# Eighty transposed tiles of layer 0 kept in HBM for layers 2 and 3 of a four-layer graph network

### What is the reference?

```python
h = relu(layernorm(x)); x = x + L0(h)   # relu(D^-.5 (adj+I) D^-.5 (h W) + b)
h = relu(layernorm(x)); x = x + L1(h)   # softmax(leaky_relu(adj * (f1 + f2')) + mask) @ h
h = relu(layernorm(x)); x = x + L2(h)   # relu((D^-.5 (adj+I) D^-.5 h) W)
h = relu(layernorm(x)); x = x + L3(h)   # hyperbolic: h_mul, h_add,
                                        # exp_map(adj @ log_map(h)), h_mul, h_add
```

### What does the change do?

Ten quarters of layer 0 (80 tiles) are copied by ScalarE a second time, unrounded, from `TP` back over the piece in `ring` that they were turned from, and stored to a scratch tensor in HBM, four tiles (1 MB) with each of 20 stores from ScalarE's queue. Layers 2 and 3 load those quarters from the scratch tensor; their steps have no transposes, and `hi` and `lo` are made from `ring`. `TP` is not turned into again before the second copy is done, and a slot of `ring` with stored tiles is loaded again after its stores have landed. Layers 2 and 3 become one list of 512 steps; layer 3 begins with quarters 0 to 2 of blocks 0 and 1, then quarter 3 of both. The positions of the work after a block are computed anew, and its GpSimd chains shrink from 58 to 52 and from 42 to 39 counted operations.

```diff
+AT_LAG = 2
+STORED0 = [(0, 0), (0, 2), (6, 3), (5, 3), (4, 2), (4, 3), (3, 2), (2, 1), (2, 3), (1, 1)]
+STORED2 = []
+SEQ = ([(1, s, c) for s in range(BLOCKS) for c in range(QUARTERS)]
+       + [(2, s, c) for s in range(2) for c in range(QUARTERS - 1)] + [(2, s, QUARTERS - 1) for s in range(2)]
+       + [(2, s, c) for s in range(2, BLOCKS) for c in range(QUARTERS)])
+WORK = [(p, s, QT * c + i, q, is_natural(p, s, c)) for q, (p, s, c) in enumerate(SEQ) for i in range(QT)]
...
+        at_d = nc.dram_tensor("at_scratch", (BLOCKS, QUARTERS, P, R4, QCOLS), F32, kind="Internal").ap()
...
-        PER2 = 58
-        PER3 = 42
+        PER2 = 52
+        PER3 = 39
...
+            def unit_used(n):
+                if UNITS0[n] in STORED0:
+                    sp.wait_ge(at_stored[n % QUARTERS], 16 * STORED0_AFTER[n])
+                else:
+                    sp.wait_ge(turned, unit_end[n])
...
+                if is_natural(p, s, c):
+                    sp.dma_start(quarter[q % QUARTERS], adj_d[s * ROWS:(s + 1) * ROWS, c * QCOLS:(c + 1) * QCOLS]
+                                 .rearrange("(r p) m -> p r m", p=P)).then_inc(adj_in[q % QUARTERS], 16)
+                else:
+                    sp.dma_start(quarter[q % QUARTERS], at_d[s, c]).then_inc(adj_in[q % QUARTERS], 16)
...
+            def gcn_passes():
+                for n in range(len(WORK) + POST_STEPS):
+                    if n < len(WORK) and WORK[n][4]:
+                        turn(n)
+                    if 0 <= n - LAG < len(WORK):
+                        product(n - LAG)
+                    for g in range(2 * BLOCKS):
+                        stages(g, n - BASE[g])
...
+                if k >= BUFS and KEPT0[k - BUFS]:
+                    pe.wait_ge(at_kept, KEPT0_BEFORE[k - BUFS] + 1)
...
+            def keep_at0(k):
+                _, j, slot = slot_of0(k)
+                act.wait_ge(lo_done, k + 1)
+                act.activation(quarter[slot][:, :, j % QT * P:(j % QT + 1) * P],
+                               TP[k % BUFS][:, :].rearrange("p (r m) -> p r m", r=R4), ACT.Copy).then_inc(at_kept, 1)
+            def store_at0(k):
+                b, j, slot = slot_of0(k)
+                cols = slice((j % QT - 3) * P, (j % QT + 1) * P)
+                act.wait_ge(at_kept, KEPT0_BEFORE[k + 1])
+                act.dma_start(at_d[b, j // QT, :, :, cols], quarter[slot][:, :, cols]).then_inc(at_stored[slot], 16)
...
-            for k in range(RUN_START[BELOW], STEPS):
-                split_hi0(k)
+            for k in range(RUN_START[BELOW], STEPS + AT_LAG + 1):
+                if k < STEPS:
+                    split_hi0(k)
+                if k - AT_LAG < STEPS and KEPT0[k - AT_LAG]:
+                    keep_at0(k - AT_LAG)
+                m = k - AT_LAG - 1
+                if KEPT0[m] and slot_of0(m)[1] % R4 == R4 - 1:
+                    store_at0(m)
...
+            def split_lo(n):
+                _, _, j, q, natural = WORK[n]
+                if natural:
+                    src = TP[NATURAL_BEFORE[n] % BUFS][:, :].rearrange("p (r m) -> p r m", r=R4)
+                else:
+                    src = quarter[q % QUARTERS][:, :, j % QT * P:(j % QT + 1) * P]
```

More of the change, by code:

```diff
@@ L12 @@
 import itertools
+import math
 from contextlib import ExitStack
@@ L36 @@
 LAG = 3
+AT_LAG = 2
 BUFS = 4
 STEPS = BLOCKS * TILES
-TAKE_SUMS, WEIGH = 3, 5
-TURN_H, EMBED_H, TAKE_PQ2, LOGS2, DOT2, TANH2, MOBIUS2, LOGS2B, LATE2 = 18, 20, 22, 21, 24, 28, 33, 39, 49
-TAKE_PQ3, TANH3, W3, LOGS3, TANH3B, MOBIUS3 = 6, 11, 22, 15, 33, 39
 LN_EPS = 1e-5
@@ L65, with is_natural, at_step @@
     POST0.append(max(RUN_START[BELOW + _o + 1] - RUN_START[BELOW] + LAG + 4, POST0[-1] + POST0_STEPS if POST0 else 0))
+STORED0 = [(0, 0), (0, 2), (6, 3), (5, 3), (4, 2), (4, 3), (3, 2), (2, 1), (2, 3), (1, 1)]
+STORED2 = []
+KEPT0 = [r >= BELOW and (b, j // QT) in STORED0 for r, (b, j1, j2) in enumerate(RUNS) for j in range(j1, j2)]
+KEPT0_BEFORE = list(itertools.accumulate((int(k) for k in KEPT0), initial=0))
+SEQ = ([(1, s, c) for s in range(BLOCKS) for c in range(QUARTERS)]
+       + [(2, s, c) for s in range(2) for c in range(QUARTERS - 1)] + [(2, s, QUARTERS - 1) for s in range(2)]
+       + [(2, s, c) for s in range(2, BLOCKS) for c in range(QUARTERS)])
+def is_natural(p, s, c):
+    return (s, c) not in STORED0 and not (p == 2 and (s, c) in STORED2)
+WORK = [(p, s, QT * c + i, q, is_natural(p, s, c)) for q, (p, s, c) in enumerate(SEQ) for i in range(QT)]
+NATURAL_BEFORE = list(itertools.accumulate((int(u[4]) for u in WORK), initial=0))
+KEPT = [p == 1 and (s, j // QT) in STORED2 for p, s, j, _, _ in WORK]
+KEPT_BEFORE = list(itertools.accumulate((int(k) for k in KEPT), initial=0))
+LAST_OF = {(p, s): n for n, (p, s, _, _, _) in enumerate(WORK)}
+BASE = []
+for _g in range(2 * BLOCKS):
+    BASE.append(LAST_OF[(_g // BLOCKS + 1, _g % BLOCKS)] + 1)
+    if _g > BLOCKS:
+        BASE[_g] = max(BASE[_g], BASE[_g - 1] + 28)
+POST_STEPS = 2 * TILES
+def at_step(us, pace):
+    return math.ceil(us / pace)
+PACE2, PACE3 = 1.1, 1.05
+LOGS_US, LOG_MAP_US, MIX_US = 1.8, 7.2, 7.8
+TAKE_SUMS, WEIGH = LAG, LAG + 2
+TURN_H, EMBED_H, TAKE_PQ2, DOT2 = 18, 20, 22, 24
+_sq1 = TURN_H * PACE2 + 0.8
+LOGS2 = at_step(_sq1 + LOGS_US, PACE2)
+TANH2 = at_step(_sq1 + LOG_MAP_US + 2.2, PACE2)
+MOBIUS2 = at_step(_sq1 + LOG_MAP_US + MIX_US, PACE2)
+_sq3 = (MOBIUS2 + 4) * PACE2 + 0.8
+LOGS2B = at_step(_sq3 + LOGS_US, PACE2)
+LATE2 = at_step(_sq3 + LOG_MAP_US, PACE2)
+TAKE_PQ3 = 6
+_sq1 = (TAKE_PQ3 + 2) * PACE3 + 0.8
+TANH3 = at_step(_sq1 + 1.8, PACE3)
+LOGS3 = at_step(_sq1 + 4.0 + LOGS_US, PACE3)
+W3 = at_step(_sq1 + 4.4 + LOG_MAP_US, PACE3)
+_sq2 = (W3 + 5) * PACE3 + 0.8
+TANH3B = at_step(_sq2 + 1.8, PACE3)
+MOBIUS3 = at_step(_sq2 + MIX_US - 0.8, PACE3)
+assert max(LATE2, MOBIUS3) + 4 < POST_STEPS
 GROUPS = TILES // R4
@@ L148, in build @@
         th = sb("th", [P, R4])
-        nrm = sb("nrm", [P, R4])
         nrc = sb("nrc", [P, R4])
@@ L224, in build @@
         turned = sem("turned")
+        at_kept = sem("at_kept")
+        at_stored = [sem(f"at_stored{i}") for i in range(4)]
         hi_done = sem("hi_done")
@@ L270, in build, with slot_of0 @@
         stored = sem("stored")
+        at_d = nc.dram_tensor("at_scratch", (BLOCKS, QUARTERS, P, R4, QCOLS), F32, kind="Internal").ap()
         block = ctx.enter_context(nc.Block())
         ROWTILE_USES = BLOCKS + L0_USES
-        QUARTER_USES = [None,
-                        [ROWTILE_USES + TILES // 2] * 2 + [ROWTILE_USES] * 2,
-                        [ROWTILE_USES + BLOCKS + TILES // 2] * 2 + [ROWTILE_USES + BLOCKS] * 2]
+        uses = [ROWTILE_USES + TILES // 2] * 2 + [ROWTILE_USES] * 2
+        IN_AFTER = []
+        for q in range(len(SEQ)):
+            uses[q % QUARTERS] += 1
+            IN_AFTER.append(uses[q % QUARTERS])
+        uses = [0] * QUARTERS
+        STORED0_AFTER = []
+        for n, bc in enumerate(UNITS0):
+            uses[n % QUARTERS] += 2 if bc in STORED0 else 0
+            STORED0_AFTER.append(uses[n % QUARTERS])
+        STORED_AFTER = []
+        for q, (p, s, c) in enumerate(SEQ):
+            uses[q % QUARTERS] += 2 if p == 1 and (s, c) in STORED2 else 0
+            STORED_AFTER.append(uses[q % QUARTERS])
+        def slot_of0(k):
+            b, j = next((b, j1 + k - RUN_START[r]) for r, (b, j1, _) in enumerate(RUNS) if k < RUN_START[r + 1])
+            return b, j, UNITS0.index((b, j // QT)) % QUARTERS
         SUMS_DMAS, CONST_DMAS = 5, 8
-        PER2 = 58
-        PER3 = 42
+        PER2 = 52
+        PER3 = 39
         def tiles_of(t, s):
@@ L345, in load @@
                              .rearrange("(r p) m -> p r m", p=P)).then_inc(adj_in[c], 16)
[L347 to L356, removed]
             def quarter_used(s, c):
@@ L390, in _ @@
                 else:
-                    sp.wait_ge(turned, unit_end[n - QUARTERS])
+                    unit_used(n - QUARTERS)
                 first = max(b * ROWS - c * QCOLS, 0)
@@ L397, in _ @@
             for e in range(2):
-                sp.wait_ge(turned, unit_end[len(UNITS0) - QUARTERS + e])
+                unit_used(len(UNITS0) - QUARTERS + e)
                 sp.dma_start(ring[:, e, :], adj_d[e * P:(e + 1) * P, :]).then_inc(adj_in[e], 16)
@@ L410, in after_layer1, with slot_free @@
                     sp.wait_ge(et_turned, ESTEPS - GROUPS * (4 - c))
-            load_pass(STEPS, after_layer1)
-            load_pass(2 * STEPS, lambda c: sp.wait_ge(turned, 2 * STEPS - TILES + QT * (c + 1)))
+            def slot_free(q):
+                p, s, c = SEQ[q]
+                if p == 1 and (s, c) in STORED2:
+                    sp.wait_ge(at_stored[q % QUARTERS], 16 * STORED_AFTER[q])
+                elif is_natural(p, s, c):
+                    sp.wait_ge(turned, STEPS + NATURAL_BEFORE[(q + 1) * QT])
+                else:
+                    sp.wait_ge(lo_done, STEPS + (q + 1) * QT)
+            for q, (p, s, c) in enumerate(SEQ):
+                if q < QUARTERS:
```

(161 more changed lines are left out.)

### Where does the old version spend its time?

How to read it: one execution, slowest core, us unless ns; L and a number is a source line. 1 busy time by engine, 2 the same in 40 slices (tenths; PEclk the granted TensorE clock), 3 DMA queues, 4 the chain that set the end, 5 groups by cost and what they waited for, 6 DMA issues and landing times.

```text
span 1537.2 us, 24267 instructions
## 1 busy us (share of the span) xinstructions
PE 1365.8 (89%) x8966; PEld 1180.7 (77%) x8966; DVE 1179.0 (77%) x1993; ACT 1027.5 (67%) x1836; POOL 364.6 (24%) x959
## 2 busy tenths in 40 slices
PE   5368998999939999999999999999999699999991
PEld 3256777888829888888888888888888578888881
DVE  3888995687699999999997567777777556666662
ACT  3467776444559999999996456766666556666662
POOL 0101002000000110111011014445554524444445
PEclk9688998999969999999999999999999899999996
DMA  9998875655425444444445456555555436666630
GB/s 331 392 370 342 330 274 191 220 219 192 165 110 176 158 160 172 167 159 162 172 166 216 165 216 219 218 198 197 209 219 204 181 141 224 222 225 225 223 98 14
DMA packets 77270, 316.78 MB, mean 206 GB/s; under 512 B 3296, under 2 KB 12640, under 8 KB 73056
## 3 DMA queue, kind: packets, MB, share of 16 engines
q1 hardware_dynamic: 76432, 315.11, 55.7%
q10 hardware_dynamic: 720, 0.13, 0.1%
HBM read 313.13 MB, written 2.10 MB: 205 GB/s over the span
## 4 chain that ended last, share of the span: by engine, by line
PE 60%; DVE 27%; POOL 5%; DMA 3%; SPq 3%; issue 1%; ACT 1%; POOLq 0%; ACTq 0%
PE TP L457 14%; PE OT L477 8%; PE OT L479 8%; PE OT L478 8%; PE TP L557 7%; DVE ring L1211 5%; DVE ring L1201 5%; DVE R L1207 4%; PE OT L580 4%; PE OT L582 3%; PE OT L581 3%; DMA ring<-in_adj_dram 3%; DVE e_beside L1211 2%; DVE e_beside L1201 2%; POOL ps L1283 2%; SPq L344 1%
## 5 line engine op out<-in xcount | busy, mean ns | idle before, releaser
L1032 DVE TENSOR_TENSOR lo<-TP,hi 128x512 fp32r<-128x512 f32 x512 | 349.0, 688 | 211.4 <-ACT hi L736 208.7
L736 ACT ACTIVATE hi<-TP 128x512 fp32r<-128x512 f32 x512 | 302.2, 597 | 224.8 <-PE TP L457 223.8
L618 PE MATMUL OT<-H,ET 128*128 128x128 f32 x2048 | 291.5, 287 | 33.5 <-ACT ET L865 32.5
L457 PEld LDWEIGHTS TP<-idf,ring 128*128 128x128 f32 x2048 | 256.0, 141 | 68.0 <-issue 0.4
L457 PE MATMUL TP<-idf,ring 128*128 128x128 f32 x2048 | 307.0, 273 | 0.0
L618 PEld LDWEIGHTS OT<-H,ET 128*128 128x128 f32 x2048 | 258.5, 198 | 55.9 <-ACT ET L865 52.0
L697 ACT ACTIVATE hi<-TP 128x512 fp32r<-128x512 f32 x256 | 151.6, 597 | 147.9 <-PE TP L557 142.1
L990 DVE TENSOR_TENSOR lo<-TP,hi 128x512 fp32r<-128x512 f32 x256 | 172.4, 686 | 70.4 <-ACT hi L697 67.6
L557 PEld LDWEIGHTS TP<-idf,ring 128*128 128x128 f32 x1024 | 133.4, 146 | 61.6 <-DMA ring<-in_adj_dram 17.8
L557 PE MATMUL TP<-idf,ring 128*128 128x128 f32 x1024 | 159.6, 281 | 23.6 <-DMA ring<-in_adj_dram 23.6
L865 ACT ACTIVATE ET<-TP 128x512 f32<-128x512 f32 x256 | 143.4, 625 | 14.9 <-PE TP L603 14.8
(11 more groups left out here) (182 smaller groups left out, 2452.0 us busy)
## 6 DMA issues: line engine op xcount, KB each, us to landing
ring<-in_adj_dram SPq DMA_DIRECT2D x144, 2048.0 KB, 8.7
ring<-in_adj_dram SPq DMA_DIRECT2D x4, 1024.0 KB, 5.5
H<-in_L_gnn_inlayer_dram SPq DMA_DIRECT2D x2, 1024.0 KB, 8.3
e_beside<-in_L_gnn_inlayer_dram SPq DMA_DIRECT2D x2, 1024.0 KB, 12.9
out_dram<-X SPq DMA_DIRECT2D x8, 256.0 KB, 6.8
W<-in_L_gnn_W_dram ACTq DMA_DIRECT2D x1, 128.0 KB, 2.7
W<-in_L_gnn_W_dram SPq DMA_DIRECT2D x1, 64.0 KB, 12.3
W<-in_L_gnn_weight_dram SPq DMA_DIRECT2D x1, 64.0 KB, 11.6
```

What stands on the lines that cost most here:

```text
L457: mm = pe.transpose(TP[j % BUFS][:, r * P:(r + 1) * P], quarter[c][:, r, (j % QT) * P:(j % QT + 1) * P], idf[:, :])
L618: mm = pe.matmul(OT[i // R4][:, r * P:(r + 1) * P], ET[:, g % BUFS, k, :], H[:, g * R4 + k, :], start=(g == 0 and k == 0), stop=(g == GROU ...
L736: act.activation(hi[:, j % BUFS, :], TP[j % BUFS][:, :], ACT.Copy).then_inc(hi_done, 1)
L1032: dve.tensor_tensor(lo[:, j % BUFS, :], TP[j % BUFS][:, :], hi[:, j % BUFS, :].bitcast(F32), ALU.subtract).then_inc(lo_done, 1)
```

### What were the times without the change?

| | before |
|---|---|
| median of 3 runs | 1539.95 us (1536.84 to 1540.55) |
| profiled execution, its own time | 1538.97 us |
| its span in the trace | 1537.2 us |
| busy: PE, DVE, ACT, POOL | 89%, 77%, 67%, 24% |
| bytes read from HBM, written | 313.13 MB, 2.10 MB |
| chain of waits that ended last, by engine | PE 60%, DVE 27%, POOL 5%, DMA 3% |

### What did the forecast say?

TensorE was taken to bound layers 2 and 3, with VectorE setting the pace of steps without transposes. 1540 - 43 (ready steps) - 15 (boundary) + 9 (layer 0) = 1491 us, range 1470 to 1512.

### What happened to the run time?

Change in run time: -3.1%.

The kernel after takes 1490.67 us (median of 4 runs, 1488.50 to 1494.27) against 1539.39 us before (4 runs, 1536.84 to 1540.55). The ratio is 0.9688, 95% interval 0.9662 to 0.9714. The time forecast was 1491 us.

A forecast was written before the change was run, and what follows sets the result against it.

The forecast's parts named there:

- the gain of the ready steps: Layers 2 and 3: 160 of 512 steps lose their four transposes, claimed to save 43 us.
- the boundary: Start of layer 3: early quarters of two row blocks cut TensorE's 17.0 us wait to 2, a gain of 15 us.
- layer 0's price: Layer 0: second ScalarE copy in 80 steps, issue of 20 stores and buffers held longer, claimed to cost 9 us more.
- two copies make 1.20 us a step, just over the step's 1.18: Layer 0: one ScalarE copy takes 0.60 us, so two were claimed to slightly exceed a step's time.
- I take three quarters: Layers 2 and 3: 43 us of a possible 57, as work between tiles comes in lumps and four buffers smooth little.
- ceiling of 57 us: Layers 2 and 3: most that 160 steps without transposes can save, 80 x 0.34 + 80 x 0.38 us.
- The loss to lumps: Layers 2 and 3: work between the tiles comes in lumps, so only 43 of 57 us was expected.
- a ready step runs at VectorE's pace: Layers 2 and 3: without transposes TensorE needs less than VectorE's 0.92 and 0.80 us a step, saving 0.34 and 0.38.
- The other side: Slower case: unhidden second copy adds 48 us in layer 0, ready steps save 20, boundary 15: 1553 us; slower, chance 0.05.

### Why the sum of the prediction was met, and which of its terms were not

The prediction of 1491 us came within 0.4 us of the measured 1490.67, and that closeness is luck: the gain of the ready steps was put about 14 us too high, against 4 to 6 us too little for the boundary and 7 us too much for layer 0's price.

**The main cause.** Of the 48.7 us (47.9 against the runs of the kernel before beside the experiments), 20.7 come from the one list with layer 3's new order (with no tile kept, the kernel took 1517.84 us against 1538.58 before), and 27.2 from the kept tiles: ready steps worth 29.2 us, less a price of 2.0 in layer 0 (with the copies and stores made but every tile still turned, 1519.82 us). Within layers 2 and 3 the traces show 25.0 of the 29.2 us; the rest lies ahead of layer 2 in code that the two kernels share, and is put down to scatter between executions.

**The boundary of layers 2 and 3**, put at 15 us by shrinking TensorE's 17.0 us wait to 2, closed altogether. No wait for layer 3's features is left in the trace after. With the plain order put back alone, the kernel took 1509.51 us, 18.8 more than the kernel after, and a single wait of 16.5 us for the features stood in its trace. The mechanism was right and the term 4 to 6 us too small: 2 us were kept for a rest that did not come, and the wait was priced by its length alone. TensorE's granted clock had fallen while it stood, and the first steps behind the wait ran at half pace. In the kernel before, two stretches of the same length from just behind the wait:

```profile
1232.20:1236.80 4.60, 4.60 (x15) 3.81 (x16) 0.69 (x1) 0.60 (x1) 0.00 (x0) 0.50 0.02 4
1236.80:1241.40 4.60, 4.60 (x29) 3.87 (x29) 2.53 (x4) 2.88 (x5) 0.00 (x0) 1.00 0.00 0
```

At the granted clock of 0.50 (1.2 GHz) TensorE got through 15 instructions, at 1.00 (2.4 GHz) through 29. The first two steps took 2.15 us each (starts at 1232.14, 1234.30 and 1236.43 us) in place of 1.14, 2.0 us more. Layer 3 took 322.4 us before and 303.4 with the list alone, 19.0 less, which is the 17.0 us of the wait and these 2.0; another 1.0 of the list's 20.7 lies in the tail behind layer 3.

**Layer 0's price**, put at 9 us, measured 2.0, and even that lies inside the spread of runs. The step that failed is "two copies make 1.20 us a step, just over the step's 1.18". The 1.18 us is a step of layer 3. In the second part of layer 0 the first and the last `lo` of the kernel before started at 240.9 and 419.9 us, 179.0 / 143 = 1.25 us a step, so two copies fit under TensorE. Between 250 and 400 us TensorE was busy all 150 us before and after, while ScalarE's busy time rose from 72.0 to 107.4 us. The stores beside the loads raised the DMA engines' share from 0.58 to 0.84 in that stretch. From the first to the last `lo` the part took 178.5 us in the kernel after.

**The ready steps**, put at 43 us, brought 29.2 by the times and 25.0 by the traces of layers 2 and 3. The step that failed is "I take three quarters" of a ceiling of 57 us; they reached half of it or less.

The ceiling was the average step less VectorE's average share of it, 0.34 and 0.38 us a step, and no run shows it wrong. TensorE alone would give more. Where no work of a block stands beside them, its turned steps follow each other after 1.14 us and its ready steps after 0.70, so the transposes cost 0.44 us a step and 160 steps could give 70 us. The 0.60 us of busy time per step that the transposes' row showed was no measure of this, since it overlaps the products' rows: in the trace four transposes start at 872.41 us and take 0.60, and the next product starts at 872.76. The Trainium skill says in "Perfetto Trace Analysis", section "Identifying the Most-Contended Engine", that matmul busy time is not a good measure of how close TensorE is to its roofline; this trace agrees that it misleads, with 0.60 us busy against 0.44 us gained by leaving the transposes out.

The loss to lumps was larger than allowed for. VectorE does 0.69 us of `lo` in a ready step as in a turned one, and the work after a block stands in line between those. While TensorE needed 1.14 us a step this fitted beside it; at 0.70 us it does not. With `lo` computed for 128 of the 512 columns in ready steps, 0.29 us in place of 0.69 (the other columns left as they were), the kernel took 1465.22 us, 25.5 less. So VectorE's time in the ready steps holds back nearly as much as they bring, and their loads do not limit them: a ready unit then ran in 6.23 us with loads at 341 GB/s. That "a ready step runs at VectorE's pace" was right for the larger part of the loss.

The rest is 70 - 29.2 - 25.5 = 16 us by the times, and 70.4 - 25.0 - 26.6 = 19 by the traces of layers 2 and 3, which took 625.7 us with every tile turned, 600.7 in the kernel after and 574.1 with the short `lo`. Of this, 10.3 us show as idle time of TensorE in that last kernel: 5.2 still wait for `lo`, and 4.9 for inputs of the work after a block, which TensorE meets at fixed places in its list (2.6 for the normalised rows, 2.3 for their turned copy). The remaining 5 to 9 us were not traced one by one; the loading of weights waits longer for `lo` there than the products do, 13.5 us against 5.2. In one unit the ready steps saved only 0.7 us (10.55 to 9.85), where the same unit without such work beside it saved 3.2, and the short `lo` only 0.4 more. That these waits vanish with other places was read from the traces and not tried.

**The other side**, 1553 us with the second copy not hidden, did not come: the copies with their stores cost 2.0 us where 48 were feared.

### What carries over to other kernels?

What leaving out work of the busiest engine gives is read from a stretch where nothing else stands beside it: here 0.44 us a step from the starts of the products in two neighbouring units, 70 us in all, and the chip gave 25 to 29. Most of the rest turned into waits for the next engine, whose queue holds its own work in a fixed order; moving that work to other places for the shorter steps is what the traces suggest, and it was not tried here. A long wait of the busiest engine can cost more than its length: here 17.0 us of waiting and 2.0 more at the lower clock behind it. A price in another stage is worked out with that stage's own step, not with one from elsewhere.

### What did the runs show of the hardware?

VectorE's 512-column subtraction took 687 ns whether its first input lay in PSUM or in SBUF, and 289 ns for 128 columns: (687 - 289) / 384 = 1.04 ns a column, which leaves about 156 ns fixed, an estimate from these two lengths. The Trainium skill gives (N + 151) / 0.96 ns for an fp32 `tensor_tensor` add of N columns, in "VectorE: DVE Perf Modes", section "The TRN2 errata — SBUF-src ops pay a fixed extra latency per instruction", and 691 ns at 512; the 687 ns of the subtraction agree. ScalarE's copy of 512 columns took 624 ns from SBUF and 595 from PSUM.

Four fp32 transposes of 128x128 between fp32r products of 512 columns cost TensorE 0.44 us together, although the trace gives each of them 272 ns; the products followed one another after 0.23 us (0.70 for three) at a granted clock of 1.00. After a wait of 17.0 us that clock was 0.50, and 1.00 again 4.6 us into the work.

Stores of 1 MB from ScalarE's queue, beside loads of 2 MB, took the DMA engines to a share of 0.88 between 330 and 370 us, with 323 GB/s, in the kernel that copies and stores and still turns every tile; TensorE was busy for all 40 us.
